# Output-projection weights cast to bf16 in DRAM during heads 12 to 14, and two modulation groups moved into head 15

**Profiler page.** How to read it: one execution, slowest core, us unless ns; L and a number is a source line. 1 busy time by engine, 2 the same in 40 slices (tenths; PEclk the granted TensorE clock), 3 DMA queues, 4 the chain that set the end, 5 groups by cost and what they waited for, 6 DMA issues and landing times.

```text
span 2097.6 us, 31316 instructions; the slowest of 8 cores (2054.7 to 2097.6 us)
## 1 busy us (share of the span) xinstructions
PE 1860.5 (89%) x11847; PEld 1095.8 (52%) x11971; DVE 759.0 (36%) x1381; ACT 468.5 (22%) x740; POOL 317.3 (15%) x549
## 2 busy tenths in 40 slices
PE   2448899999999999999769999999898898999598
PEld 1224566666666666666434444655554554555243
DVE  3442234444444444444446641111011111110187
ACT  2331222233222223322212330111111011011111
POOL 1110011111111111100100013222121221211121
PEclk9778888899999999999879999999999999999799
DMA  9997388999999999984596496988998999999976
GB/s 213 234 210 120 51 111 119 126 123 137 133 140 131 141 133 139 133 114 70 105 168 212 143 188 124 203 203 227 189 247 223 190 248 213 209 242 189 237 267 254
DMA packets 85336, 359.77 MB, mean 172 GB/s; under 512 B 13952, under 2 KB 14592, under 8 KB 75648
## 3 DMA queue, kind: packets, MB, share of 16 engines
q0 software_dynamic: 66624, 281.35, 77.4%
q1 hardware_dynamic: 18560, 76.34, 10.1%
HBM read 524.93 MB, written 86.64 MB: 292 GB/s over the span
## 4 chain that ended last, share of the span: by engine, by line
PE 70%; DMA 18%; DVE 6%; issue 4%; ACT 2%; POOL 1%; DVEq 0%; SPq 0%; POOLq 0%; ACTq 0%
PE pj L785 11%; PE pj L756 9%; PE sc L928 8%; DMA rD<-wd 7%; PE pj L769 5%; PE sc L892 5%; PE pj L892 5%; PE pj L847 4%; PE pj L958 4%; DMA xl<-ximg 3%; DMA gy<-yd,slots 3%; PE pz L834 3%; PE sc L804 3%; PE pj L741 3%; DMA wo<-wo 2%
## 5 line engine op out<-in xcount | busy, mean ns | idle before, releaser
L928 PE MATMUL sc<-xgT,rD 128*128 128x320 bf16 x2048 | 281.3, 300 | 1.3 <-DVE xgT L1231 1.3
L756 PE MATMUL pj<-hT,rA 128*128 128x512 bf16 x995 | 244.1, 396 | 9.6 <-DVE hT L1266 3.0
L785 PE MATMUL pj<-wv,hT 128*128 128x256 bf16 x2048 | 251.7, 278 | 0.7 <-issue 0.7
L928 PEld LDWEIGHTS sc<-xgT,rD 128*128 128x128 bf16 x2048 | 201.0, 98 | 81.3 <-issue 1.4
L1354 ACT ACTIVATE pb<-sc,negm 128x2048 bf16<-128x2048 f32 (+7 forms) x128 | 155.4, 1218 | 389.0 <-DVE negm L1113 273.7
L1113 DVE TENSOR_REDUCE negm<-sc 128x1 f32<-128x2048 f32 (+7 forms) x128 | 169.2, 1354 | 192.1 <-PE sc L806 191.8
L785 PEld LDWEIGHTS pj<-wv,hT 128*128 128x128 bf16 x2048 | 200.4, 100 | 30.2 <-issue 2.1
L1129 DVE COPY pt<-trf 128x1024 bf16<-128x1024 bf16 (+1 forms) x160 | 102.0, 638 | 188.6 <-PE trf L819 188.5
L756 PEld LDWEIGHTS pj<-hT,rA 128*128 128x128 bf16 x1024 | 101.5, 101 | 130.6 <-issue 43.4
L741 PE MATMUL pj<-rA,silu_rep 128*128 128x512 bf16 x363 | 98.3, 421 | 34.2 <-DMA rA<-wmod 22.1
L769 PE MATMUL pj<-hT,rA 128*128 128x512 bf16 x512 | 127.9, 390 | 0.1
(11 more groups left out here) (145 smaller groups left out, 2107.0 us busy)
## 6 DMA issues: line engine op xcount, KB each, us to landing
rA<-wmod POOLq DMA_DIRECT2D x96, 512.0 KB, 22.5
rD<-wbf POOLq DMA_DIRECT2D x84, 512.0 KB, 17.0
rD<-wd POOLq DMA_DIRECT2D x64, 512.0 KB, 20.3
wbf<-wg POOLq DMA_DIRECT2D x42, 512.0 KB, 28.9
wbf<-wu POOLq DMA_DIRECT2D x42, 512.0 KB, 28.4
xl<-ximg SPq DMA_DIRECT2D x16, 1024.0 KB, 11.5
yd<-yp SPq DMA_DIRECT2D x32, 512.0 KB, 7.4
rD<-wg POOLq DMA_DIRECT2D x22, 512.0 KB, 14.3
```

What stands on the lines that cost most here:

```text
L756: mm = t.matmul(ps, wk[:, d * 128:(d + 1) * 128], hT[:, d * 2048 + q * 512:d * 2048 + (q + 1) * 512], start=(d == 0), stop=(d == DC - 1))
L785: mm = t.matmul(ps[:, k * 256:(k + 1) * 256], hT[:, c0:c0 + 128], wvb[g % 2][d // 8][:, (d % 8) * 256:(d % 8 + 1) * 256], start=(d == 0), ...
L928: mm = t.matmul(sc[:, 1024 + w * 512:1024 + w * 512 + CAP], ring2_buf(u)[:, d * 128:(d + 1) * 128], xgT[e % 2][:, d * CAP:(d + 1) * CAP], ...
```

**Old kernel.**

| | us |
|---|---|
| median of 3 runs | 2119.82 |
| lowest, highest run | 2112.61, 2144.64 |
| the profiled execution, own time | 2099.43 |
| span of its slowest core (core 0) | 2097.6 |
| spans of the other cores | 2054.7 to 2093.0 |
| TensorE matmul busy, core 0 | 1860.5 (89%) |
| weight load busy | 1095.8 (52%) |
| VectorE busy | 759.0 (36%) |
| ScalarE busy | 468.5 (22%) |
| GpSimd busy | 317.3 (15%) |

**Task.**

```python
mod = (_silu(L0_c) @ L0_wmod).reshape(4, 6, 1, -1)          # 24 groups of 512 columns ("M")
sa, ca, ga, sb, cb, gb = (mod[:, i] for i in range(6))
h = _layernorm(x) * (1 + ca) + sa
q, k, v = (einsum('bsd,hed->bhse', h, W) for W in (W_Q, W_K, W_V))      # 16 heads of 128
z = softmax(causal(q @ k.T * scale)) @ v                               # "S", "N", "T", "Z"
x = x + ga * einsum('bhse,hde->bsd', z, W_O)                            # "O"
h = _layernorm(x) * (1 + cb) + sb
x = x + gb * (routed top-2 of 8 experts + sigmoid gate * shared expert)  # the second half
```

**Change tried.** The 16 blocks of W_O are copied to a bf16 scratch in DRAM (`d_wob`), 3 in head 12, 6 in head 13, 7 in head 14, on GpSimd's queue; `wo` waits for all sixteen copies and then loads bf16 from the scratch. Modulation group 22 leaves head 13 and 23 leaves head 14; both run in head 15 before the output projection. The ring's order follows.

```diff
-MOD_HEAD = {**{h: (8 + h,) for h in range(12)}, 12: (20,), 13: (21, 22), 14: (23,)}
-MOD_ORDER = MOD_FRONT + tuple(j for h in range(15) for j in MOD_HEAD[h])
+MOD_HEAD = {**{h: (8 + h,) for h in range(12)}, 12: (20,), 13: (21,), 14: (), 15: (22, 23)}
+MOD_ORDER = MOD_FRONT + tuple(j for h in range(16) for j in MOD_HEAD[h])
+WO_AFTER = {12: ((2, 0), (2, 2), (1, 0)), 13: ((3, 0), (3, 2), (2, 0), (2, 1), (2, 2), (1, 0)),
+            14: ((3, 0), (3, 1), (3, 2), (3, 3), (2, 0), (2, 1), (2, 2))}
...
@@ def order_heads():
         if h == 15:
             total = 250.0
+            o.more = itertools.chain(units_m(22), units_m(23))
...
                 if h == 15 and it == ("Z", 3, 3):
+                    o.rest()
                     o.more = woven(15)
...
+            elif 12 <= h < 15 and it[0] == "T" and it[1:] in WO_AFTER[h]:
+                o.add(("wocast", nwo))
+                nwo += 1
...
+    d_wob = nc.dram_tensor("wobf", [16, 128, 2048], BF16)
...
-    for h in range(15):
-        ring += [("K", h + 1), ("Q", h + 1)] + [("M", j, dq) for j in MOD_HEAD[h] for dq in range(4)]
+    for h in range(16):
+        if h < 15:
+            ring += [("K", h + 1), ("Q", h + 1)]
+        ring += [("M", j, dq) for j in MOD_HEAD[h] for dq in range(4)]
...
+                elif kind == "wocast":
+                    u = a[0]
+                    g.dma_start(d_wob[u, :, :], d_wo[u // 4, u % 4, :, :]).then_inc(s_wocast, 16)
                 elif kind == "wo":
+                    g.wait_ge(s_wocast, 16 * 16)
                     g.wait_ge(pe_k, 64)
                     g.wait_ge(pe_q, 32)
                     g.wait_ge(pe_v, 64)
                     for u in range(16):
-                        g.dma_start(wob[u // 4][...], d_wo[u // 4, u % 4, :, :]).then_inc(s_wo[u], 16)
+                        g.dma_start(wob[u // 4][...], d_wob[u, :, :]).then_inc(s_wo[u], 16)
```

More of the change, by code:

```diff
@@ L1 @@
+import itertools
 import numpy as np
@@ L211, in order_heads @@
     o = Order()
-    ncast = 0
+    ncast = nwo = 0
     o.add(("S", 0, 7))
@@ L549, in build_nc @@
     s_cast = [sem(f"s_cast{e}") for e in range(1, NE)]
+    s_wocast = sem("s_wocast")
     s_wo = [sem(f"s_wo{u}") for u in range(16)]
@@ L1661, in gpsimd_program @@
                     for u in range(16):
-                        g.dma_start(wob[u // 4][:, (u % 4) * 2048:(u % 4 + 1) * 2048], d_wo[u // 4, u % 4, :, :]).then_inc(s_wo[u], 16)
+                        g.dma_start(wob[u // 4][:, (u % 4) * 2048:(u % 4 + 1) * 2048], d_wob[u, :, :]).then_inc(s_wo[u], 16)
                 elif kind == "O" and a == (5, 0, 0, NH):
```

**Predicted.** The prediction took TensorE to bound the kernel, starved by two DMA transfers where the change acts. Its gains, 11 + 3 + 8 = 22 us, less a little lost again, gave 18 us: 2102 us, range 2072 to 2130 us.

**After the run.** The edit cost 1.7% of the run time.

The changed kernel took 2154.27 us (median; 2148.27 to 2164.05) beside 2122.68 us for the kernel before on the same chip (four executions now): a ratio of 1.0169, 95% interval 1.0108 to 1.0231. It is slower by 1.7%, about 36 us, where a small gain was forecast, and above the forecast range of 2072 to 2130 us. Medians in this text are over all executions, ratios over those in the faster of two states in which the same kernel can run.

The account below looks back on a forecast made before the run.

Parts of the forecast that it names:

- the stall at the seam of heads 13 and 14: Heads 13 to 14: one 18.56 us key load in the chain; removing it saves 11 us waiting, some 3 us reduced clock.
- they remove nothing, but stand where TensorE idled: Head 15: the 32 modulation matmuls moved there fill idle time under W_O's load; 8 us taken as won.
- in modulation blocks of group 23 that queue behind W_O: Head 15: a little of the 22 us sum is lost again there; 18 us put on the median.
- half of 16 us: Head 15: 7.4 us idle, perhaps 5 us half clock, 3.5 us W_O waits; 8 us won, as bf16 loads await copies.
- The adverse case named in the prediction: Heads 13 and 14: copies fill the DMA engines, ring loads behind starve TensorE, W_O comes 20 us later; 2135 us.

**Why the prediction was wrong.**

**The main cause.** Modulation groups 22 and 23 were put ahead of head 15's transposes in TensorE's order, and the last two weight blocks of group 23 were queued behind the step that loads W_O. TensorE waited 44.8 us for modulation weights, 29.3 us of it for one block; before, its waits for modulation weights, keys and W_O in that part of the kernel came to 14.6 us together. The move alone, with no copy and W_O loaded from f32 as before, took 2126.11 us beside 2089.31 for the kernel before, ratio 1.016 (1.0101 to 1.022), as much as the whole change (1.0169): W_O was issued sooner there, but its f32 load held the block longer. The copies alone took 2093.03 us, ratio 1.0017 (0.9991 to 1.0043).

**Right in kind, too large in size: the stall at the seam of heads 13 and 14 goes.** The prediction took 11 us of waiting and 3 us of reduced clock as won, since head 15's keys load earlier. They do: they are issued at 952.0 us where before had 988.6, and no wait for them is left. With the move alone W_O was issued 166.5 us after the last copy of expert weights instead of 177.5, 11 us sooner. (That copy ends head 11, before the change acts, and so is a mark from which traces of different chips can be compared.) Some 4 us of that are the 16 matmuls of group 22 that no longer stand ahead of it (they took 3.62 us in the trace; group 23's stood behind W_O's issue before too), which leaves about 7 us, half of the 14. And it was no gain of time: it was spent in the next stall, where TensorE waited for a block whose landing W_O's loads decided.

**Wrong, and the step that failed: "they remove nothing, but stand where TensorE idled", with only "a little" lost "in modulation blocks of group 23 that queue behind W_O".** The mechanism was seen and sized as 4 us, the step from a sum of 22 us to a forecast of 18. The filler was counted by its TensorE time and not by when its weights arrive. Before, the time under the W_O load was only in part idle: head 15's attention up to its step Z(3,3) ran there (1050 to 1076 us on core 0) and then the first of the output projection, while the last W_O block landed at 1097.6 us; only 3.5 us were waited for W_O. The change put in front of that attention eight matmuls whose weights land after W_O. So the load and the attention, which had overlapped, came one after the other: block at 1084 us, attention until 1107 us on the slowest core, then the output projection. The price is nearly the whole load: one wait of 29.3 us with bf16 weights, of 45.2 us with f32 weights and the move alone.

Two runs show the two halves of this. With the W_O step moved behind the issue of group 23's last blocks, and nothing else changed, the kernel took 2097.81 us beside 2089.31 (ratio 1.0047). With group 23 moved in TensorE's order to after head 15's step Z(3,3) and the queue left alone, it took 2127.33 us, ratio 1.008, where the changed kernel on that chip took 2153.22, ratio 1.0175.

**Partly right: the copies.** The prediction said that copies not finished in time would delay the shorter load, and won half of 16 us. They did delay it: counted from the last copy of expert weights, W_O was issued 14 us later than before, and GpSimd stood 25.1 us waiting for the last copy of W_O. With the copies alone the kernel took 1.0017 of the time before (0.9991 to 1.0043): gain and cost cancel within some us. So no run shows the 8 us; the copies by themselves gained 2 us at most. The adverse case named in the prediction, copies that bring W_O 20 us later, for 2135 us, had the direction, but neither the time (2154) nor the way: with the copies alone W_O did come 21 us later, and the kernel was slower by at most 0.4%.

**The clock added little.** While TensorE waited, its granted clock fell: 0.57 of full speed at 1050 to 1100 us, between its levels of 1.2 and 2.4 GHz. The Trainium skill (TensorE: Matmul & The Clock Gate, "What's actually happening") tells of the same two levels, the low one after idling. Four matmuls of group 23 took 1.87 us after the wait, where group 22's took 0.9 us, so the eight behind the long wait cost some 1.5 us more (3.3 us against 1.8). Most of the attention behind them and the first 19 output-projection matmuls ran at the low level too (the matmuls in 6.08 us, 0.32 us each, and later ones 0.216 us each), but that is no cost of the change, since they did so before:

```profile
1076.11 5.98 PE L847 MATMUL pj<-wo,zp 128*128 128x512 bf16 x19 [0.78 <-DVE zp L1137]
```

**Still open.** With one copy in place of sixteen the kernel was 0.7% slower than before, and with the W_O step put later 0.5%. The first still has a 22 us wait for group 23, the second 14.6 us behind copies; how the rest divides between the copies and the lost filler of heads 13 and 14 wasn't separated. The difference between the two traces also grows or shrinks in the expert half, from core to core: core 1 is 35 us late at its last output-projection matmul and 71 us at its end, core 5 is 36 and 24 us late. No run was made on that.

**What to carry to other kernels.**

Before moving a block of matmuls as filler into an idle stretch, look up when its operands can land: find its loads in the issuing engine's order and what waits and transfers stand ahead of them. On an engine that runs its steps in order, filler that waits is worse than no filler, since all that stands behind it waits too. Where a bulk load must share a queue with a ring, issue the ring's remaining blocks first: the last two are 1 MB beside 8.4 MB of W_O here, and moving one step took away most of the loss.

**What the runs showed of the hardware.**

A load that casts f32 to bf16 moved at little more than half the rate of a bf16 load, counted in bytes written, as if what it reads set its time. The DMA view of before, 1055 to 1095 us, f32 loads of W_O alone (first line busy tenths, second GB/s, in 40 slices):

```profile
DMA  9999899998999889999999989999999999998989
GB/s 160 148 160 152 135 180 152 152 184 131 188 176 156 139 164 201 205 172 184 176 143 180 176 148 188 184 172 201 172 168 184 168 152 168 180 184 147 205 143 168
```

and of the changed kernel, 1050 to 1090 us, where the bf16 loads run from the fifth slice to about the thirty-second:

```profile
DMA  4319899899998999999999999999999899950000
GB/s 94 70 12 66 287 393 270 250 254 315 348 303 266 315 324 315 328 311 328 348 307 332 365 344 307 336 291 295 361 303 262 168 213 221 209 98 0 0 0 0
```

The first has a mean of 169 GB/s written, so 338 GB/s read (an estimate, as f32 has twice the bytes); the second has a mean of 308 over the slices of the bf16 loads, with single slices up to 393. The Trainium skill (DMA: Bandwidth & Descriptors, "Where 436 GB/s comes from") puts the memory's limit for one core at about 358 GB/s; both means lie under it and near it.

Copies to DRAM were dearer. From 1005 to 1050 us of the changed kernel, with copies and a few ring loads under way, the DMA view has a mean of 124 GB/s at engines busy 98% of the time in the software queue. An estimate from that: 0.52 MB at 124 GB/s is 4.2 us a copy, 67 us of DMA time for sixteen, spent beforehand to shorten one load from 46 us to about 25.

The kernel before differed by 1.6% between two chips (2089.31 and 2122.68 us; 2117.08 on a third), and the lead of the faster one is there before the change acts: the last expert copy was issued at a mean of 843.1 to 845.8 us in four kernels there, and at 858.0 to 858.8 us in three traces of the other two (850.3 us in the trace of before on the first chip, a quick execution). The copies of W_O ran at much the same pace on all three: 34.9 and 35.2 us from the issue of the last to the issue of W_O with the changed kernel on the first and third, and 33.7 us on the second with two loads of the ring between.
